# The last feed-forward layer's products made from 16-bit float parts, with weights scaled by a power of two

## The edit

The parts of the last layer's operands are held as float16 instead of float32r: the weights' (`uwh`, `uwl`), the input rows' (`ux`) and the product's (`oh`, `ol`). They lie in the lower half of the same places, and the stored copy of the input rows in DRAM is half as large. The largest magnitude of each of the three weight tensors is found in the last expert, and its power of two is turned into a factor; ScalarE multiplies the weights by it as it copies them out of PSUM, and the scales behind the products take it out again. The expert layer keeps float32r.

```diff
@@ -228,7 +228,7 @@
-        xs_dram = nc.dram_tensor("xs_dram", (KEPT, P, 2 * DC * STEP * P), F32R, kind="Internal").ap()
+        xs_dram = nc.dram_tensor("xs_dram", (KEPT, P, 2 * DC * STEP * P), F16, kind="Internal").ap()
...
+            wmaxes = peak[:, 0:E * QE]
+            WS, WI, XW, OUT = 16, 19, 22, 24
+            wpeak, wtop = qs[:, WS:WS + 3], qs[0:3, WI:WI + 1]
+            wdiag = qs[0:3, XW:XW + 3]
+            f_scale, f_turn = sem("f_scale"), sem("f_turn")
...
+                act.wait_ge(f_scale, 7)
                 for i, wT in enumerate((wupT, wgateT)):
                     for c in range(DC):
                         act.wait_ge(f_wt, i * DC + c + 1)
-                        act.copy(wT[:, c, :], bank[i * DC + c][:, 0:HI]).then_inc(f_cp, 1)
+                        act.activation(wT[:, c, :], bank[i * DC + c][:, 0:HI], ACT.Copy, scale=qs[:, WS + i:WS + i + 1]).then_inc(f_cp, 1)
                 for g in range(2):
                     act.wait_ge(f_wt, 2 * DC + g + 1)
                     act.wait_ge(e_put, PUT - 16 * CT)
-                    act.copy(wdownT[:, g * 3:g * 3 + 3, :], bank[g][:, 0:3 * D].rearrange("p (c d) -> p c d", c=3)).then_inc(f_cp, 1)
+                    act.activation(wdownT[:, g * 3:g * 3 + 3, :], bank[g][:, 0:3 * D].rearrange("p (c d) -> p c d", c=3), ACT.Copy,
+                                   scale=qs[:, WS + 2:WS + 3]).then_inc(f_cp, 1)
...
-                uwh, uwl = (sb(first, f"uw{part}", [P, DC * HI], F32R) for part in "hl")
-                ux = [sb(first, f"ux{i}", [P, 2, FW], F32R) for i in range(2)]
+                uwh, uwl = (sb(first, f"uw{part}", [P, DC * HI])[:].bitcast(F16)[:, 0:DC * HI] for part in "hl")
+                ux = [sb(first, f"ux{i}", [P, 2 * FW])[:].bitcast(F16)[:, 0:2 * FW].rearrange("p (a w) -> p a w", a=2) for i in range(2)]
...
-            oh, ol = ([sb(fs, f"o{part}{i}", [P, FW], F32R) for i in range(3)] for part in "hl")
+            oh, ol = ([sb(fs, f"o{part}{i}", [P, FW])[:].bitcast(F16)[:, 0:FW] for i in range(3)] for part in "hl")
...
-                    pool.tensor_tensor(ux[s % 2][:, 1, :], xnT[:, s, :], ux[s % 2][:, 0, :].bitcast(F32), ALU.subtract).then_inc(u_lp, 1)
+                    pool.tensor_tensor(ux[s % 2][:, 1, :], xnT[:, s, :], ux[s % 2][:, 0, :], ALU.subtract).then_inc(u_lp, 1)
...
-                        pool.tensor_tensor(uwl[:, cols], wdownT[:].rearrange("p c d -> p (c d)")[:, cols], uwh[:, cols].bitcast(F32),
+                        pool.tensor_tensor(uwl[:, cols], wdownT[:].rearrange("p c d -> p (c d)")[:, cols], uwh[:, cols],
                                            ALU.subtract).then_inc(m_w, 1)
...
                     dve.tensor_tensor(uwl[:].rearrange("p (c n) -> p c n", c=DC)[:, :, cols], wT[:, :, cols],
-                                      uwh[:].rearrange("p (c n) -> p c n", c=DC)[:, :, cols].bitcast(F32), ALU.subtract).then_inc(u_wl, 1)
+                                      uwh[:].rearrange("p (c n) -> p c n", c=DC)[:, :, cols], ALU.subtract).then_inc(u_wl, 1)
 
...
-                    dve.tensor_tensor(ux[s % 2][:, 1, :], uxi[s % 2], ux[s % 2][:, 0, :].bitcast(F32), ALU.subtract).then_inc(u_l, 1)
+                    dve.tensor_tensor(ux[s % 2][:, 1, :], uxi[s % 2], ux[s % 2][:, 0, :], ALU.subtract).then_inc(u_l, 1)
...
+                ch.step(dve.tensor_scalar(qs[:, XW:XW + 2], qs[:, WI:WI + 2], qs[:, 0:1], None, ALU.mult))
...
-                ch.link(dve.tensor_tensor(qs[:, 12:13], qs[:, 12:13], qs[:, 0:1], ALU.mult))
+                ch.link(dve.tensor_tensor(qs[:, 12:13], qs[:, 12:13], qs[:, XW + 1:XW + 2], ALU.mult))
                 ch.link(dve.tensor_scalar(qs[:, 4:5], qs[:, 12:13], 1.0 / QMAX, 1e-12, ALU.mult, ALU.max))
                 ch.link(dve.reciprocal(qs[:, 13:14], qs[:, 4:5]))
-                dve.tensor_tensor(qs[:, 5:6], qs[:, 13:14], qs[:, 0:1], ALU.mult).then_inc(y_qs, 1)
+                dve.tensor_tensor(qs[:, 5:6], qs[:, 13:14], qs[:, XW + 1:XW + 2], ALU.mult).then_inc(y_qs, 1)
...
+                ch.step(dve.tensor_tensor(qs[:, OUT:OUT + 1], qs[:, 2:3], qs[:, WI + 2:WI + 3], ALU.mult))
...
-                    dve.scalar_tensor_tensor(y[i % 2], bank[i % 2][:], qs[:, 2:3], x3[i % 2][:], ALU.mult, ALU.add).then_inc(m_y, 1)
+                    dve.scalar_tensor_tensor(y[i % 2], bank[i % 2][:], qs[:, OUT:OUT + 1], x3[i % 2][:], ALU.mult, ALU.add).then_inc(m_y, 1)
 
                 first_half()
+                ch.wait()
...
-                    dve.tensor_tensor(ol[t % 3][:], oi[t % 6], oh[t % 3][:].bitcast(F32), ALU.subtract).then_inc(m_l, 1)
+                    dve.tensor_tensor(ol[t % 3][:], oi[t % 6], oh[t % 3][:], ALU.subtract).then_inc(m_l, 1)
...
                     def block_scales(e):
                         blocks = wblk[:, bass.ds(e * QE, QE), :]
+                        peaks = wmaxes[:, bass.ds(e * QE, QE)]
                         dve.wait_ge(f_dve, e * 5 + 1)
-                        dve.tensor_reduce(wmax[:], blocks, AX.X, ALU.max, apply_absolute_value=True).then_inc(f_dve, 1)
+                        dve.tensor_reduce(peaks, blocks, AX.X, ALU.max, apply_absolute_value=True).then_inc(f_dve, 1)
                         dve.wait_ge(f_dve, e * 5 + 2)
-                        dve.tensor_scalar(wmax[:], wmax[:], 1.0 / 7, 1e-12, ALU.mult, ALU.max).then_inc(f_dve, 1)
+                        dve.tensor_scalar(wmax[:], peaks, 1.0 / 7, 1e-12, ALU.mult, ALU.max).then_inc(f_dve, 1)
                         dve.wait_ge(f_dve, e * 5 + 3)
                         dve.reciprocal(winv[:], wmax[:]).then_inc(f_dve, 1)
...
+                    def largest_scales(e):
+                        dve.wait_ge(f_dve, e * 5 + 3)
+                        dve.tensor_reduce(wpeak, wmaxes.rearrange("p (w n) -> p w n", w=3), AX.X, ALU.max).then_inc(f_scale, 1)
+
+                    def largest_of_all():
+                        dve.wait_ge(f_turn, 1)
+                        dve.tensor_reduce(wtop, bank[0][0:3, 2 * D - P:2 * D], AX.X, ALU.max).then_inc(f_scale, 1)
+                        dve.wait_ge(f_scale, 2)
+                        dve.tensor_scalar(wtop, wtop, 1.0 / 7, 1e-12, ALU.mult, ALU.max).then_inc(f_scale, 1)
+                        dve.wait_ge(f_scale, 3)
+                        dve.tensor_scalar(wdiag, ident[0:3, 0:3], wtop, None, ALU.mult).then_inc(f_scale, 1)
+
+                    def powers_of_two():
+                        up, down = qs[:, WS:WS + 3].bitcast(I32), qs[:, WI:WI + 3].bitcast(I32)
+                        dve.wait_ge(f_turn, 2)
+                        dve.tensor_scalar(down, bank[0][:, D:D + 3].bitcast(I32), 0x7f800000, None, ALU.bitwise_and).then_inc(f_scale, 1)
+                        dve.wait_ge(f_scale, 5)
+                        dve.tensor_scalar(up, down, -1.0, float((254 + 11) << 23), ALU.mult, ALU.add).then_inc(f_scale, 1)
+                        dve.wait_ge(f_scale, 6)
+                        dve.tensor_scalar(down, down, float(-(11 << 23)), None, ALU.add).then_inc(f_scale, 1)
+
                     def expert(e, i, more):
                         block_scales(e)
+                        if not more:
+                            largest_scales(e)
                         for c in range(HC):
                             dve.wait_ge(e_gate, e * HC + c + 1)
...
@@ -2265,6 +2298,10 @@
                                               ALU.mult).then_inc(e_hT, 1)
                             if c == 0:
                                 quantized(e)
+                            if c == 1 and not more:
+                                largest_of_all()
+                            if c == 2 and not more:
+                                powers_of_two()
                             if c and more:
                                 h_lo(e, c - 1)
                             if not more and c < HC - 1:
@@ -2364,10 +2401,17 @@
                                                    wp[i][:, m, d * H + c * P:d * H + (c + 1) * P], xp[i][:, d, :],
                                                    start=(n == 0), stop=(n == len(parts) - 1))
                             mm.then_inc(e_h, 1)
+                            if c == 1 and not more:
+                                pe.wait_ge(f_scale, 1)
+                                pe.transpose(bank[0][0:3, 2 * D - P:2 * D], wpeak, ident).then_inc(f_turn, 1)
+                            if c == 2 and not more:
+                                pe.wait_ge(f_scale, 4)
+                                pe.matmul(bank[0][:, D:D + 3], ones[0:3, :], wdiag, start=True, stop=True).then_inc(f_turn, 1)
                         if more:
                             turned(e + 1, 1 - i)
                         pe.wait_ge(e_yw, e * CT + 2 * CT)
                         if not more:
+                            pe.wait_ge(f_scale, 5)
                             for k, first, last in ((0, 0, HC - 1), (1, 0, HC - 1), (0, HC - 1, HC), (1, HC - 1, HC), (2, 0, HC), (3, 0, HC)):
```

(25 more changed lines are left out.)

## The computation

```python
def act_qdq(x):                       # 16 bits, one scale for the whole tensor
    qmax = 2.0 ** (ACT_BITS - 1) - 1.0
    scale = jnp.maximum(jnp.max(jnp.abs(x)) / qmax, 1e-12)
    return jnp.clip(jnp.round(x / scale), -qmax - 1.0, qmax) * scale
def lpbq_dequant(w):                  # 4 bits, a scale for each block of 32
    ...
    s = jnp.maximum(jnp.max(jnp.abs(wb), axis=-1, keepdims=True) / qmax, 1e-12)
    wq = jnp.clip(jnp.round(wb / s), -qmax - 1.0, qmax) * s
    return wq.reshape(O, I)
x = act_qdq(x)
up = act_qdq(x @ lpbq_dequant(w_up).T)        # 256 -> 768
gate = act_qdq(x @ lpbq_dequant(w_gate).T)    # 256 -> 768
sig = fixed_qdq_u16(jax.nn.sigmoid(gate))
gate = act_qdq(gate * sig)
o = act_qdq(gate * up)
return o @ lpbq_dequant(w_down).T             # 768 -> 256
```

## Baseline

| | |
|---|---|
| time, median of three runs | 817.49 us (813.66 to 818.08) |
| span of the profiled execution | 814.1 us |
| mean granted TensorE clock | 0.933 of full |
| TensorE busy, products | 690.2 us (85%) |
| TensorE busy, weight loads | 529.5 us (65%) |
| VectorE / ScalarE / GpSimd busy | 632.6 / 486.0 / 313.7 us |
| share of the chain that ended last: L2101, L2157 | 13%, 8% |

### One profiled run, no edit

How to read it: one execution, slowest core, us unless ns; L and a number is a source line. 1 busy time by engine, 2 the same in 40 slices (tenths; PEclk the granted TensorE clock), 3 DMA queues, 4 the chain that set the end, 5 groups by cost and what they waited for, 6 DMA issues and landing times.

```text
span 814.1 us, 11786 instructions
## 1 busy us (share of the span) xinstructions
PE 690.2 (85%) x4152; PEld 529.5 (65%) x4152; DVE 632.6 (78%) x1244; ACT 486.0 (60%) x621; POOL 313.7 (39%) x249
## 2 busy tenths in 40 slices
PE   6882029999999888999999999999999999009998
PEld 5761026899888754566566656577887888007998
DVE  5988894887777388887767675987888899997654
ACT  2223012554454437796896886666655999796873
POOL 4353604377677735234422420003440444693000
PEclk9995558999999999999999999999999999658999
DMA  9927523456644570010013000003310743201343
GB/s 299 339 81 257 200 80 110 127 137 146 178 88 58 108 254 1 1 47 27 1 47 130 1 27 27 27 27 133 127 52 1 261 152 131 76 0 53 125 135 104
DMA packets 59540, 84.95 MB, mean 104 GB/s; under 512 B 7904, under 2 KB 47712, under 8 KB 57952
## 3 DMA queue, kind: packets, MB, share of 16 engines
q1 hardware_dynamic: 49936, 61.09, 22.3%
q0 software_dynamic: 7872, 21.11, 10.5%
q10 hardware_dynamic: 1680, 2.08, 0.8%
HBM read 53.73 MB, written 30.54 MB: 104 GB/s over the span
## 4 chain that ended last, share of the span: by engine, by line
PE 63%; DVE 14%; ACT 7%; issue 4%; POOL 3%; DMA 1%; POOLq 0%; DVEq 0%; ACTq 0%
PE bank L2101 13%; PE bank L2363 11%; PE bank L2157 8%; PE bank L2387 5%; PE bank L1448 3%; PE bank L1482 3%; PE bank L1505 3%; PE bank L1542 3%; PE bank L1502 3%; DVE above L783 2%; PE bank L1463 2%; PE bank L1486 2%; ACT wgateT L2050 1%; DVE qx L1179 1%; ACT qT L1331 1%
## 5 line engine op out<-in xcount | busy, mean ns | idle before, releaser
L1305 ACT ACTIVATE x<-bank,bic 128x512 f32<-128x512 f32 x160 | 106.2, 697 | 34.1 <-PE bank L1482 32.6
L1179 DVE TENSOR_REDUCE qx<-bank 128x4 fp32r<-128x616 f32 x128 | 98.2, 796 | 27.0 <-PE bank L1448 25.6
L2101 PE MATMUL bank<-ux,uwh 128*128 128x512 f32 x384 | 96.6, 393 | 0.2 <-ACT ux L1995 0.2
L2101 PEld LDWEIGHTS bank<-ux,uwh 128*128 128x128 f32 x384 | 72.5, 189 | 16.0 <-issue 0.6
L1482 PE MATMUL bank<-qT,K 128*128 128x512 f32 x128 | 61.5, 490 | 3.5 <-ACT x L1305 2.0
L2324 ACT ACTIVATE wgateT<-bank 128x512 f32<-128x512 f32 x32 | 19.2, 599 | 65.7 <-PE bank L2363 65.7
L1448 PE MATMUL bank<-Kb,qTb 128*128 128x308 bf16 x256 | 53.2, 298 | 4.9 <-DVE qx L1179 2.2
L2101 PE MATMUL bank<-ux,uwl 128*128 128x512 f32 x192 | 52.0, 393 | 0.0
L1106 POOL CAST qx<-q 128x1024 fp32r<-128x1024 f32 x8 | 8.5, 1068 | 112.7 <-PE bank L1463 104.0
L2363 PE MATMUL bank<-xh,wh 128*128 128x512 f32 x128 | 50.0, 390 | 0.3 <-DVE xl L2297 0.3
L2363 PE MATMUL bank<-xl,wh 128*128 128x512 f32 x128 | 50.0, 390 | 0.0
(11 more groups left out here) (420 smaller groups left out, 2029.0 us busy)
## 6 DMA issues: line engine op xcount, KB each, us to landing
xs_dram<-ux POOLq DMA_DIRECT2D x6, 1024.0 KB, 4.2
ux<-xs_dram POOLq DMA_DIRECT2D x6, 1024.0 KB, 5.3
x_dram<-x SPq DMA_DIRECT2D x4, 1024.0 KB, 5.5
xr<-in_w1T SPq DMA_DIRECT2D x8, 512.0 KB, 3.8
xr<-in_w3T SPq DMA_DIRECT2D x8, 512.0 KB, 4.7
xr<-in_w2T SPq DMA_DIRECT2D x8, 512.0 KB, 6.5
row_dram<-xn SPq DMA_DIRECT2D x8, 512.0 KB, 3.1
x_dram<-xr SPq DMA_DIRECT2D x8, 512.0 KB, 2.9
```

Source lines behind the costliest of these rows:

```text
L1179: dve.tensor_reduce(qx[:, k, g * GH:(g + 1) * GH, MROW].rearrange("p (u h) -> p u h", u=2), pair[i][:].rearrange("p (u x) -> p u x", u=2)[ ...
L1305: act.activation(pr[g % 2][h], S_[u % 2], ACT.Exp, bias=bic[:, s // 2, h // GH:h // GH + 1]).then_inc(p_done, 1)
L2101: mm = pe.matmul(bank[j][:, m * TB:(m + 1) * TB], w[:, c * HI + cols:c * HI + cols + P], x[:, part, c * TB:(c + 1) * TB], start=(w is uwh ...
```

## A guess before measuring

TensorE's products were taken to bound the gate and down passes (loads always busy in the latter), ScalarE and VectorE the up pass. 817.5 - 2.5 - 4.0 + 0.5 = 811.5 us, taken as 812.3, range 808.5 to 816.5.

## Measured

New time over old: 0.9963, so close to no change.

The changed kernel takes 813.49 us (median of 20 runs, 812.39 to 815.12) against 816.64 us before (20 runs, 813.36 to 819.67). The ratio is 0.9963, with a 95% interval of 0.9951 to 0.9975: 3.1 us faster. The profiled execution spans 810.6 us, against 814.1 before, at the same mean granted clock of 0.933.

The account below looks back on a forecast made before the run.

Parts of the forecast that it names:

- faster by over 0.5%: Whole kernel: the outcome given the highest chance, 0.56.
- the less likely case, within 0.5%: Whole kernel: time within 0.5% of before, chance 0.33.
- 0.8 us out of caution: Total: 812.3 us taken instead of the sum 811.5, as the gate pass's 9 ns may belong to every product, whatever the format.
- Gate pass: Second feed-forward layer, TensorE never stops: 222 ns per product against 213 for its columns; 288 x 9 ns, 2.5 us gained.
- Down pass: Second feed-forward layer: 576 products of 256 columns fall from 65.73 to 61.5 us as half-size weight loads hide; 4 us gained.
- the columns alone: Down pass: 107 ns per product of 256 columns, against 114 ns before.
- Up pass and elementwise stage: Second feed-forward layer: no gain; in the up pass a faster TensorE only waits for ScalarE and VectorE; elementwise stages not shorter.
- The feared way to a slower time: Elementwise stage: slower 16-bit GpSimd subtractions and narrow casts outweigh the products' gain, about 822 us; slower by over 0.5%, chance 0.11.
- The scaling's price: Last expert: a few tiny VectorE operations and two small products add about 0.3 us on the path.
- The 0.2 us counted for one more operation ahead of the down pass: Before the down pass: one more tiny operation adds 0.2 us.

## Afterwards

### Why the prediction was right, and where it missed

**The main cause.** The time fell by 3.1 us (0.9963, 0.9951 to 0.9975) because the 16-bit parts bring the products of the gate and the down pass closer together, from 229 to 217 ns and from 114 to 110 ns, and the scaling takes back somewhat over half of that. With the scaling kept and the parts put back to float32r the kernel took 820.41 us, 1.0048 (1.0031 to 1.0066) of before: the scaling costs about 3.9 us, and the 16-bit form gives back 0.9963/1.0048 = 0.9915, about 6.9 us. The stages of the traces show 5.3 us of those 6.9 (3.03 in the gate pass, 2.31 in the down pass); the other 1.6 us was found in no stage where the change has work, and it is no more than the intervals of the two ratios allow (about 1.8 us together). Of the scaling's cost about 3 us is a single tiny VectorE operation in the last expert, which waited 4.69 us behind four clears on GpSimd: with that operation moved behind the clears the kernel took 810.4 us, 0.9925 (0.9896 to 0.9955) of before.

**The total.** The forecast was 812.3 us in a range of 808.5 to 816.5, and most likely faster by over 0.5%. The time, 813.49 us, is in the range; the gain is 0.37%, so the less likely case, within 0.5%, came true. The sign was right. That the sum came near is partly luck: the scaling took 3.9 us where 0.5 was counted, an error of 3.4 us to the slow side. Three things hid most of it. The forecast had added 0.8 us out of caution, the kernel before took 816.64 us in twenty runs and not the 817.49 of three, and the 16-bit form gave back 6.9 us by the timed runs where 6.5 was counted.

**Gate pass: mechanism right, size low.** The prediction took 9 ns off each of 288 products of 512 columns, as what stood above the time of the columns, and wrote 2.5 us (the product is 2.6). The pass became 3.03 us shorter, in all three traces with 16-bit parts alike (69.15 us against 72.18, 72.30 and 72.13 with float32r, all at the full granted clock). The 9 ns came from 90 products in a window of 20 us; such a count includes the products that reach across its edges. The chain has 264 products in 60.40 us, which is 229 ns, and 263 in 56.95 us after, 217 ns: 12 ns each. The last 24 of the 288 are not on the path, because VectorE's search for the largest magnitude ends later than they do; 264 x 12 ns is 3.2 us.

**Down pass: mechanism right, size high.** The prediction let the 114 ns of a product fall to the 107 ns of its 256 columns alone, for 4 us. It fell to 110 ns (from 114.1 to 109.5), which is 2.6 us over 576 products, and the stage became 2.31 us shorter. Two things were missed. One is "the columns alone": products of both shapes keep 3 ns above their columns. By the Trainium skill, VectorE: DVE Perf Modes, section The TRN2 errata, a product takes 6 cycles beside its columns, which is 216 ns for 512 and, worked out as an estimate, 109 ns for 256; the trace of the changed kernel agrees with 217 and 110 ns, and float32r stands above that with 229 and 114. The other is the start. ScalarE was said to have room for the new pace, but the products of the third tile began only at 749.37 us, when ScalarE had converted their operand (748.28 + 1.04 us); the 48 products before them took 5.7 us from 743.66 us, 0.4 us more than at 110 ns each. The clock has to be alike in such a comparison. At a granted clock of 1.00 in the first 5 us of the products the stage is 72.18 us with float32r and 69.87 with 16-bit parts. The two other traces with float32r (72.95 and 72.96 us, clock 0.79 and 0.81) and the two others with 16-bit parts (70.43 and 70.69, clock 0.79 and 0.74) are each longer, and 2.3 to 2.5 us apart.

**Up pass and elementwise stage: right.** Nothing was counted there, since ScalarE (19.9 of 20 us) and VectorE (19.2) were full. The up pass is 70.89 us before and 70.19 after, but the profile shows a granted clock of 0.97 there in both; where it shows 1.00 the pass takes 69.84 and 69.83 us with float32r (the scaling alone, and the kernel before with one operation added) and 69.78 and 69.79 with 16-bit parts. The elementwise stage stays within 0.15 us in all six traces. The feared way to a slower time, 16-bit work that is slower on GpSimd, did not come about: GpSimd's subtraction in that stage (512 columns) went from 1267 to 1156 ns, that of 1024 columns in the passes from 2421 to 2131, and ScalarE's casts took 1046 and then 1040 ns.

**The scaling's price: the step that failed.** The prediction called it "a few tiny VectorE operations and two small products" for 0.3 us on the path. In the two runs where none of them waits for GpSimd, the last expert's stage is 0.86 and 1.00 us longer than before, three times the price. In the changed kernel one of them, 128x3 integers from SBUF to SBUF, took 4.69 us, and the stage became 4.17 us longer (31.09 against 26.92); 3.2 to 3.3 us of that went with the wait. The 0.2 us counted for one more operation ahead of the down pass did not show: with the scaling alone that stage takes 72.95 us, and 72.96 without scaling at a like clock. Its size is not the cause, nor its arithmetic. The same operation took 0.16 us once it ran behind the clears, and 0.16 us at its old place with its source in PSUM; one operation on 128x3 floats, added alone to the kernel before, took 4.99 us there and made that kernel 1.0034 as long (1.0016 to 1.0052). In every case the waiting operation ended within 0.05 us of GpSimd's last clear. The prediction priced the operations by their size and did not look at what GpSimd did beside them, although the trace of before has the four clears from 266.5 to 271.5 us, beside the place of the new operations.

The Trainium skill has this as a rule, in SBUF — State Buffer, section Who interferes with whom: VectorE and GpSimd share one pair of ways to SBUF under an exclusive lock, and a `tensor_scalar` can claim it when its operands meet the conditions of VectorE: DVE Perf Modes, section Mode 2×_2P, which ask for SBUF and exclude PSUM. A subtraction of two SBUF tensors collides with a GpSimd instruction that reads SBUF and not with one that only writes it. The traces agree, with 4.69 us from SBUF, 0.16 us from PSUM, and 0.69 us for the subtraction beside the clears, which only write; what the subtraction does beside a GpSimd instruction that reads was not measured here.

**What stays open.** Whether the 12 and 5 ns per product come from the weight loads, which fell from 188 to 191 ns each to 98, or from the half-size moving operand was not tried apart. The Trainium skill, TensorE: Matmul & The Clock Gate, section Weight-path perf modes, states faster weight loads for whole 128-column weights that are not FP32; the trace agrees for the 16-bit parts with 98 ns, and no run here shows what they alone are worth. In the gate pass the loads were busy for 16.6 of 20 us before, so they were not plainly the limit there.

### What to carry to other kernels

Before adding even a three-element VectorE operation on SBUF to a path that ends late, look at GpSimd's timeline at that moment: it can wait for a whole row of clears, and reading PSUM instead or moving it a few microseconds avoids that. The change of number format on TensorE was worth a part of what stood above the columns of each product (12 of 16 ns, 5 of 7), so take the distance between products from the chain over hundreds of them, not from a count in a window. Before you read a difference of one microsecond between two traces as the change's, look whether the granted clock of the stage is the same in both. Ask of every stage whether another engine is already full; here that was right for the up pass and saved a wrong gain.

### What the runs showed that was not expected

- A waiting VectorE operation was not let in between four GpSimd clears that followed each other; it waited for all four, 4.69 us in the changed kernel and 4.99 us with the single float operation added. The four follow each other without a gap, and their records even overlap.
- The subtraction that makes the lower part of the down pass (1024 columns, 16-bit integers and 16-bit parts in, 16-bit parts out) took 691 ns on VectorE where it took 1223 ns with float32r. It was off the path and gained nothing. The Trainium skill, VectorE: DVE Perf Modes, section Mode 2×_1P, tells of two 16-bit values at a time, and the trace agrees with this ratio of 1.8.
- With float32r a product of 512 columns stands 229 - 213 = 16 ns above its columns at the full granted clock and one of 256 columns 114 - 107 = 7 ns, so the surplus is larger with more columns; in 16-bit parts it is 3 ns for both.
- Stages without any work of the change differ by up to 2 us between traces: the attention takes 266.45 to 267.14 us where its granted clock is 1.00 and 268.21 to 268.56 us where it is 0.99.
